# State-space scan with the input factor moved from B's table to C's table, and a reordered prologue

### Which function is being tuned?

```python
mod = t @ Wm + bm                     # t = cond; six tables of 128 features
shift_a, scale_a, gate_a, shift_ff, scale_ff, gate_ff = jnp.split(mod, 6, axis=-1)
u = _ln(y) * (1 + scale_a[:, None]) + shift_a[:, None]
Lam = Lam_re + 1j * Lam_im
Lam_bar = jnp.exp(Lam * jnp.exp(log_step))
B_bar = ((Lam_bar - 1.0) / Lam)[:, None] * (B_re + 1j * B_im)
Bu = jnp.einsum('bld,pd->blp', u, B_bar)
# xs[l] = Lam_bar * xs[l-1] + Bu[l]   (written as an associative scan over the steps)
a_y = 2.0 * jnp.einsum('blp,dp->bld', xs, C_re + 1j * C_im).real + D_diag * u
y = y + gate_a[:, None] * a_y
scale_c, shift_c = jnp.split(t @ Wc + bc, 2, axis=-1)
v = (_ln(y) * (1 + scale_c[:, None]) + shift_c[:, None]) * (1 + scale_ff[:, None]) + shift_ff[:, None]
out = y + gate_ff[:, None] * (jax.nn.gelu(v @ W1 + b1) @ W2 + b2)
```

### Which lines change?

The state is now kept without the factor q = (Lam_bar - 1)/Lam: B's table is B itself, turned and copied as soon as it has landed, and the table for odd steps is Lam_bar times it. The factor goes onto C's table: C is turned early and copied (cT), two scaled tables (same_q, other_q) are made from the parts of q with C's signs and factor 2, and two products with cT give the table that cT_pair takes. B and C are loaded once each instead of twice. In the prologue, TensorE turns B ahead of the second modulation, C ahead of the third, and does the early skip products before turning the first chunk; ScalarE copies gate_a's tables before the sine, the scaled unit tables for Lam_bar move to VectorE, and the load of the gelu table goes ahead of the second chunk's normalisation. On VectorE the state of the first pair goes ahead of the second chunk's mean, and the split of b2 comes later. In turn 2 of the pipeline gelu of the second hidden tile goes ahead of the normalisation, as it did in turn 1. GpSimd no longer waits for B's table before it makes the carry matrices.

```diff
@@ -234,15 +236,12 @@
             load_lam(Lam_re, 0, lam_landed)
             load_x(0)
             sp.dma_start(wmod[:, 2 * D:6 * D], Wm[:, 2 * D:6 * D]).then_inc(wmod_landed, 16)
-            for table, upper, lower in ((b_swapped, B_im, B_re), (b_parts, B_re, B_im)):
-                sp.dma_start(table[0:P, :], upper).then_inc(b_landed, 16)
-                sp.dma_start(table[P:R, :], lower).then_inc(b_landed, 16)
+            sp.dma_start(b_parts[0:P, :], B_re).then_inc(b_landed, 16)
+            sp.dma_start(b_parts[P:R, :], B_im).then_inc(b_landed, 16)
             load_x(1)
             sp.dma_start(wmod[:, 6 * D:8 * D], Wc).then_inc(wc_landed, 16)
-            sp.dma_start(c_parts[:, 0::2, :], C_re.rearrange("d (o p) -> d o p", o=1).broadcast_to([D, 2, P])) \
-              .then_inc(c_landed, 16)
-            sp.dma_start(c_parts[:, 1::2, :], C_im.rearrange("d (o p) -> d o p", o=1).broadcast_to([D, 2, P])) \
-              .then_inc(c_landed, 16)
+            sp.dma_start(c_parts[:, 0, :], C_re).then_inc(c_landed, 16)
+            sp.dma_start(c_parts[:, 1, :], C_im).then_inc(c_landed, 16)
             load_x(2)
             sp.dma_start(w1_sb[:, :], W1).then_inc(w1_landed, 16)
             sp.dma_start(w2_sb[:, :, :], W2.rearrange("(f k) d -> k f d", k=D)).then_inc(w2_landed, 16)
...
@@ -334,7 +333,6 @@
                 link(pool.tensor_tensor(re_im[:, :], re, im, ALU.mult), 1)
                 pool.tensor_tensor(lam_bar[:, 0, 1:2], re_sq[:, :], im_sq[:, :], ALU.subtract)
                 link(pool.tensor_tensor(lam_bar[:, 1, 1:2], re_im[:, :], re_im[:, :], ALU.add), 2)
-                pool.wait_ge(b_bar_ready, 1)
                 pool.tensor_tensor(carry_part[:, :, :], same_part[:, :].unsqueeze(1).to_broadcast(by_row),
                                    lam_bar[:, 0, :].unsqueeze(2).to_broadcast(by_row), ALU.mult)
                 link(pool.tensor_tensor(carry_part2[:, :, :], other_part[:, :].unsqueeze(1).to_broadcast(by_row),
...
@@ -462,11 +460,9 @@
             for k in range(4):
                 dve.memset(series_even[:, k:k + 1], SERIES[2 * k])
                 dve.memset(series_odd[:, k:k + 1], SERIES[2 * k + 1])
-            dve.memset(sign[:, :], 1.0)
             dve.memset(minus_sign[:, :], -1.0)
             link(dve.memset(c_sign[:, :], -2.0))
             for at in (0, 2 * P):
-                dve.memset(sign[at:at + P, :], -1.0)
                 dve.memset(minus_sign[at:at + P, :], 1.0)
                 ins = dve.memset(c_sign[at:at + P, :], 2.0)
             ins.then_inc(signs_ready, 1)
...
@@ -531,15 +527,16 @@
             note(dve.tensor_scalar(power_m1, power, -1.0, None, ALU.add))
             link(dve.reciprocal(inv_norm2, norm2))
             note(dve.scalar_tensor_tensor(s1, s2[:, 1:2], f4, s2[:, 0:1], ALU.mult, ALU.add))
-            note(dve.tensor_tensor(ratio_re, lam_re, inv_norm2, ALU.mult))
-            link(dve.tensor_tensor(ratio_im, lam_im, inv_norm2, ALU.mult))
+            note(dve.scalar_tensor_tensor(ratio_re, lam_re, inv_norm2, c_sign[:, :], ALU.mult, ALU.mult))
+            link(dve.scalar_tensor_tensor(ratio_im, lam_im, inv_norm2, c_sign[:, :], ALU.mult, ALU.mult))
             note(dve.scalar_tensor_tensor(decay, s1, f_power, power, ALU.mult, ALU.add))
             link(dve.scalar_tensor_tensor(decay_m1, s1, f_power, power_m1, ALU.mult, ALU.add))
 
 
+
             sin, sin_half = sines[:, 0:1], sines[:, 1:2]
             half_sq, cos, cos_m1, num_re, t1, t2 = (cell() for _ in range(6))
-            q_re, minus_q_im, signed_q_im = (cell() for _ in range(3))
+            c_q_re, c_minus_q_im = c_q[:, 0:1], c_q[:, 1:2]
             lam_bar_re, lam_bar_im = lam_bar[:, 0, 0:1], lam_bar[:, 1, 0:1]
             dve.wait_ge(sines_ready, 1)
             note(dve.tensor_tensor(half_sq, sin_half, sin_half, ALU.mult))
...
@@ -548,18 +545,20 @@
             note(dve.tensor_scalar(cos, half_sq, -2.0, 1.0, ALU.mult, ALU.add))
             note(dve.tensor_scalar(cos_m1, half_sq, -2.0, None, ALU.mult))
             dve.wait_ge(lam_bar_ready, 1)
+            dve.wait_ge(other_ready, 1)
+            dve.tensor_scalar(other_turned[:, :], other_all[0:R, :], lam_bar_im[0:R, :], None, ALU.mult) \
+               .then_inc(turned_ready, 1)
+            dve.wait_ge(chain, count["chain"])
+            dve.tensor_tensor(lam_bar_re, decay, cos, ALU.mult).then_inc(lam_bar_ready, 1)
+            note(dve.scalar_tensor_tensor(num_re, decay_m1, cos, cos_m1, ALU.mult, ALU.add))
             note(dve.tensor_tensor(t1, lam_bar_im, ratio_im, ALU.mult))
             link(dve.tensor_tensor(t2, lam_bar_im, ratio_re, ALU.mult))
-            dve.tensor_tensor(lam_bar_re, decay, cos, ALU.mult).then_inc(lam_bar_ready, 1)
-            link(dve.scalar_tensor_tensor(num_re, decay_m1, cos, cos_m1, ALU.mult, ALU.add))
-            link(dve.scalar_tensor_tensor(minus_q_im, num_re, ratio_im, t2, ALU.mult, ALU.subtract))
-            note(dve.tensor_scalar(signed_q_im, minus_q_im, sign[:, :], None, ALU.mult))
-            note(dve.scalar_tensor_tensor(q_re, num_re, ratio_re, t1, ALU.mult, ALU.add))
-            dve.wait_ge(b_landed, 4 * 16)
-            dve.wait_ge(chain, count["chain"])
-            link(dve.tensor_scalar(b_bar_part[:, :], b_swapped[:, :], signed_q_im[0:R, :], None, ALU.mult))
-            dve.scalar_tensor_tensor(b_bar[:, :], b_parts[:, :], q_re[0:R, :], b_bar_part[:, :],
-                                     ALU.mult, ALU.subtract).then_inc(b_bar_ready, 1)
+            dve.wait_ge(lam_bar_ready, 2)
+            dve.wait_ge(ident_ready, 1)
+            dve.tensor_scalar(same_turned[:, :], ident[0:R, 0:R], lam_bar_re[0:R, :], None, ALU.mult) \
+               .then_inc(turned_ready, 1)
+            dve.scalar_tensor_tensor(c_minus_q_im, num_re, ratio_im, t2, ALU.mult, ALU.subtract).then_inc(q_ready, 1)
+            dve.scalar_tensor_tensor(c_q_re, num_re, ratio_re, t1, ALU.mult, ALU.add).then_inc(q_ready, 1)
 
             def low_w1():
                 dve.wait_ge(w1_hi_ready, 1)
...
@@ -682,13 +681,12 @@
 
             scale_input(0)
             raw1(1)
+            state(0, 0)
             mean1(1)
-            state(0, 0)
             raw_stats_of(0, 2, [0, 1])
             state(0, 1)
             raw_stats_of(0, 2, [2, 3])
             mean1(2)
-            split_b2()
             gate_state(0)
             add_state(0)
             raw2(0)
...
@@ -700,6 +698,7 @@
             raw_stats_of(0, 3, [0, 1, 2])
             state(1, 1)
             scale_input(2)
+            split_b2()
             raw_stats_of(0, 3, [3])
             mean1(3)
             gate_state(1)
...
@@ -797,48 +796,54 @@
             act.wait_ge(modT_in_psum, 1)
             nc.scalar.copy(shift1T[:, :], p_y[0][:, 0:NB])
             nc.scalar.activation(scale1T[:, :], p_y[0][:, NB:2 * NB], ACT.Identity, bias=1.0).then_inc(modT_ready, 1)
+            act.wait_ge(bT_odd_zeroed, 1)
+            act.wait_ge(bT_plain_in_psum, 1)
+            nc.scalar.copy(bT_odd[:, 1, :], p_y[1][:, even]).then_inc(bT_ready, 1)
+            nc.scalar.copy(bT[:, even], p_y[1][:, even]).then_inc(bT_ready, 1)
+            act.wait_ge(mod_b_in_psum, 1)
+            nc.scalar.copy(gate_a[:, :], p_h[0][:, 0:D])
+            nc.scalar.copy(shift_ff[:, :], p_h[0][:, D:2 * D])
+            nc.scalar.copy(d_rows[:, :], p_h[0][:, 2 * D:3 * D]).then_inc(gate_a_ready, 1)
             act.wait_ge(angles_ready, 1)
             nc.scalar.activation(sines[:, :], angles[:, :], ACT.Sin).then_inc(sines_ready, 1)
             act.wait_ge(d_col_landed, 16)
             nc.scalar.activation(d_diag[:, :], ident[:, :], ACT.Identity, scale=d_col[:, :]).then_inc(d_diag_ready, 1)
+            act.wait_ge(cT_plain_in_psum, 1)
+            nc.scalar.copy(cT[:, :], p_y[0][0:R, 0:D]).then_inc(cT_plain_ready, 1)
             norm1(0)
-            act.wait_ge(lam_bar_ready, 2)
-            act.wait_ge(other_ready, 1)
-            nc.scalar.activation(other_turned[:, :], other_all[0:R, :], ACT.Identity, scale=lam_bar[0:R, 1, 0:1]) \
-              .then_inc(turned_ready, 1)
-            nc.scalar.activation(same_turned[:, :], ident[0:R, 0:R], ACT.Identity, scale=lam_bar[0:R, 0, 0:1]) \
-              .then_inc(turned_ready, 1)
-            act.wait_ge(mod_b_in_psum, 1)
-            nc.scalar.copy(gate_a[:, :], p_h[0][:, 0:D])
-            nc.scalar.copy(shift_ff[:, :], p_h[0][:, D:2 * D])
-            nc.scalar.copy(d_rows[:, :], p_h[0][:, 2 * D:3 * D]).then_inc(gate_a_ready, 1)
             act.wait_ge(mod_c_in_psum, 1)
             nc.scalar.activation(scale_ff[:, :], p_h[1][:, 0:D], ACT.Identity, bias=1.0)
             nc.scalar.activation(scale_c[:, :], p_h[1][:, 2 * D:3 * D], ACT.Identity, bias=1.0)
             nc.scalar.copy(shift_c[:, :], p_h[1][:, 3 * D:4 * D]).then_inc(ff_tables_ready, 1)
+            act.wait_ge(b1_in_psum, 1)
+            nc.scalar.copy(b1_col[:, :], p_y[0][:, D:D + NF])
             act.wait_ge(bT_in_psum, 1)
```

(102 more changed lines are left out.)

### Where does the old version spend its time?

The page is one execution under the profiler, slowest core; times in us unless marked ns, Lnnn a source line. Parts: engine busy times, 40 slices in busy tenths (PEclk is TensorE's granted clock), DMA queues, the critical chain, the costliest instruction groups (busy, mean ns, idle before and its releaser), DMA issues.

```text
span 103.5 us, 2070 instructions
## 1 busy us (share of the span) xinstructions
PE 96.7 (93%) x669; PEld 84.0 (81%) x669; DVE 77.5 (75%) x303; ACT 54.5 (53%) x121; POOL 65.2 (63%) x118
## 2 busy tenths in 40 slices
PE   3997989999999999999789999999999999999990
PEld 3894479798596989788678898989798989888990
DVE  5298886998798899999379977976695489908062
ACT  0602939794285233882777295649547352373700
POOL 2976478645974998799979897896949704000000
PEclk9999999999999999999999999999999999999999
DMA  1678991000000000200200020002001100020202
GB/s 34 146 213 212 330 306 59 6 3 0 3 0 0 0 6 3 101 0 0 101 6 0 0 101 0 0 0 103 5 0 41 60 0 0 9 101 0 101 25 76
DMA packets 4889, 5.57 MB, mean 54 GB/s; under 512 B 1160, under 2 KB 2702, under 8 KB 4879
## 3 DMA queue, kind: packets, MB, share of 16 engines
q1 hardware_dynamic: 4460, 5.25, 15.7%
q10 hardware_dynamic: 290, 0.20, 0.7%
q0 software_dynamic: 128, 0.00, 0.1%
HBM read 3.35 MB, written 2.10 MB: 53 GB/s over the span
## 4 chain that ended last, share of the span: by engine, by line
PE 71%; DVE 12%; POOL 8%; ACT 3%; issue 3%; POOLq 0%; DVEq 0%
PE p_y L1021 20%; PE p_h L986 6%; PE p_t L867 6%; PE p_h L987 5%; PE p_h L990 5%; PE p_h L983 4%; PE p_bc L949 3%; DVE raw_stats L450 3%; POOL rstd L289 3%; PE p_bc L903 3%; PE p_bc L920 2%; PE p_bc L921 2%; PE p_bc L962 2%; PE p_bc L871 2%; PE p_bc L1021 2%
## 5 line engine op out<-in xcount | busy, mean ns | idle before, releaser
L790 ACT ACTIVATE h<-p_h,b_col 128x512 f32<-128x512 f32 x32 | 21.7, 685 | 28.0 <-PE p_h L990 24.3
L1021 PE MATMUL p_y<-w_sb,h 128*128 128x128 f32 x232 | 30.6, 277 | 1.0 <-ACT h L790 1.0
L1021 PEld LDWEIGHTS p_y<-w_sb,h 128*128 128x128 f32 x232 | 28.1, 192 | 1.8 <-ACT h L790 1.5
L289 POOL TENSOR_TENSOR rstd<-var_eps,minus_half 128x4 f32<-128x4 f32 x16 | 16.8, 1048 | 0.2
L765 ACT ACTIVATE n<-x_sb,norm_bias,rstd 128x128 f32<-128x128 f32 x32 | 13.2, 483 | 1.0 <-POOL norm_bias L294 1.0
L986 PE MATMUL p_h<-v_hi,w_lo 128*128 128x512 f32 x28 | 12.3, 439 | 0.0
L987 PE MATMUL p_h<-v_hi,w_hi 128*128 128x512 f32 x28 | 11.0, 394 | 0.0
L990 PE MATMUL p_h<-v_lo,w_hi 128*128 128x512 f32 x28 | 11.0, 394 | 0.0
L775 ACT ACTIVATE n<-y,norm_bias,rstd 128x128 f32<-128x128 f32 x20 | 8.2, 482 | 2.7 <-POOL norm_bias L294 2.7
L321 POOL TENSOR_TENSOR skip<-skip_part,x_shifted 128x512 f32<-128x512 f32 x6 | 7.6, 1274 | 2.1 <-DVE w L638 1.3
L283 POOL TENSOR_SCALAR var_eps<-mean_var 128x4 f32<-128x4 f32 x16 | 3.8, 240 | 8.1 <-DVE mean_var L457 7.5
(11 more groups left out here) (224 smaller groups left out, 200.9 us busy)
## 6 DMA issues: line engine op xcount, KB each, us to landing
x_sb<-in_x_dram SPq DMA_DIRECT2D x8, 256.0 KB, 4.7
out_dram<-y SPq DMA_DIRECT2D x7, 256.0 KB, 2.0
w_sb<-in_L_cond_W_dram SPq DMA_DIRECT2D x2, 256.0 KB, 4.5
wmod<-in_L_cond_Wm_dram SPq DMA_DIRECT2D x1, 256.0 KB, 3.5
out_dram<-y SPq DMA_DIRECT2D x4, 64.0 KB, 1.5
wmod<-in_L_cond_Wm_dram ACTq DMA_DIRECT2D x1, 128.0 KB, 2.4
wmod<-in_L_cond_Wc_dram SPq DMA_DIRECT2D x1, 128.0 KB, 3.1
cond_sb<-in_cond_dram ACTq DMA_DIRECT2D x1, 64.0 KB, 1.9
```

What stands on the lines that cost most here:

```text
L289: pool.tensor_tensor(rstd[k][:, c, :], var_eps[k][:, c, :], minus_half[:, :], ALU.pow) \
L790: nc.scalar.activation(h[:, c % 2, f, :], p_h[f % 2][:, :], ACT.Gelu_apprx_tanh, bias=b1_col[:, f:f + 1]).then_inc(h_ready, 1)
L1021: ins = pe.matmul(ff_bank[:, j * D:(j + 1) * D], h[:, c % 2, f, j * NB:(j + 1) * NB], w2_sb[:, f, :], start=False, stop=ends)
```

### How long did it take before?

| | |
|---|---|
| median of 3 | 106.39 us (106.22 to 106.63) |
| profiled execution | 105.23 us, span 103.5 us |
| TensorE busy | 96.7 us, 93% of the span |
| VectorE busy | 77.5 us, 75% |
| GpSimd busy | 65.2 us, 63% |
| ScalarE busy | 54.5 us, 53% |
| granted TensorE clock | 1.0 |
| chain that ended last, by engine | TensorE 71%, VectorE 12%, GpSimd 8%, ScalarE 3%, issue 3% |

### What happened to the run time?

Change in run time: +1.2%.

The changed kernel took 107.27 us (median of 7, 106.53 to 107.51) against 106.16 us (7 runs, 105.94 to 106.63): a ratio of 1.0118 with a 95% interval of 1.0083 to 1.0152. It is slower by 1.1 us; 2.0 us faster was forecast.

The account below looks back on a forecast made before the run. TensorE was taken to bound the kernel, running nearly without a gap. Prologue 1.1 us (1.4 less some 0.3) plus turn 2's 0.9 us made 2.0 us, so 104.4 us from 106.39, range 103.5 to 105.7.

Parts of the forecast that it names:

- The prologue: Up to the first output product: 1.09 + 0.26 + 0.5 - 0.44 = 1.4 us gained, 1.1 us counted.
- a deduction: Prologue: some 0.3 us of gain expected lost, as the second chunk's normalisation moves up less than the first output.
- The first two terms: Prologue: early skip products (1.09 us) and turning C and b1 (0.26 us) move into TensorE's wait for ScalarE.
- The third term: Prologue: copying B's even table before the chunk exists takes away most of TensorE's 0.5 us wait for that copy.
- The new products for C's table: Prologue: two added products cost about twice 0.22 us, 0.44 us in the sum.
- Turn 2: Pipeline turn 2: second gelu ahead of the normalisations removes nearly all of TensorE's 1.0 us wait; 0.9 us counted.
- The way to the other side: Prologue: ScalarE's queue 2 us late delays first output and turns about 1 us net, to 107.4 us; slower 0.06.

### Why was the prediction wrong?

The change made the kernel slower by 1.1 us where 2.0 us faster was forecast. The main cause has two parts. In the prologue (the work up to the first output product), TensorE had no wait for the first normalised chunk in seven of the eight executions that were profiled (one each of both kernels and of six variants of them), so work moved ahead of that chunk had nothing to fill, while the work that the change adds for B's and C's tables cost its full length: net about 0.66 us lost, an estimate from the traces. And VectorE's split of b2, moved late, holds back GpSimd: 0.43 us. That is 1.09 us of the 1.1 us measured (interval 0.9 to 1.6 us).

One sum shows that nothing else is missing behind the prologue. VectorE's first gating (the first output times gate_a) starts right behind the first output product. In every profiled execution the time is the start of that gating plus 86.5 to 86.6 us in the three kernels whose split of b2 is not late (105.23 less 18.65 us in the kernel before), and plus 87.0 us in the five in which it is (106.97 less 19.95 us in the changed one). By this sum the medians put the first gating about 0.7 us later than before, 20.3 us against 19.6 us, which agrees with the 0.66 us.

- **The prologue: 1.4 us of gain, 1.1 us after a deduction.** The forecast took the 1.09 us of skip products, 0.26 us of turning C and b1 and a 0.5 us wait for the copy of B's table out of the time, because TensorE waited for the first normalised chunk and the moved work was to lie in that wait. The first two terms, 1.35 us, are the step that failed first. Even in the trace that the forecast read, the wait was too short for them: TensorE turned that chunk in 1.29 us, against 0.60 us where the chunk is ready, so it held about 0.7 us. And in that trace a pair of products of 128 columns came down from 0.43 to 0.22 us at about 5.5 us. In the seven other traces, two of them with TensorE's order of before up to that point, it stays at 0.43 us until somewhere between 9.3 and 12 us. Then TensorE has no wait ahead of the chunk, and the order of its work there hardly matters: with the skip products moved alone, the old kernel went from 106.20 to 106.00 us, with an interval that holds no change, and the stretch from the third modulation (TensorE's last group of products for the tables made from cond) to the first output product got 0.2 us shorter, not 1.09 us. The third term came true: the 0.5 us wait stands also in both slow-starting traces of the old order and in none of the changed one.
- **The new products for C's table: 0.44 us.** They took 0.64 us. Making them twice lengthened that stretch by 0.46 us and the time by 0.5 to 0.7 us, so work added here lies wholly on the path. From the end of the first modulation (9.34 us in both traces) to the end of the first output product it lasts 10.49 us with the old order and b2 split late; there the second modulation ran slow throughout (0.85, 0.85 and 0.43 us for what lasts 0.43, 0.43 and 0.22 us at the fast rate: 1.05 us too much), which leaves 9.44 us. In the changed kernel it lasts 10.59 us, with slow products too; with the sine put back alone, where they were fast from about 9.3 us on, 10.10 us. So the new order costs about 0.66 us, an estimate across executions. About 0.5 us of it is spent ahead of the end of the third modulation: B's turning (0.21 us), the two products behind it (0.63 in place of 0.43 us) and C's turning (0.11 us). Behind that it is 0.17 us longer (6.78 against 6.61 us), although the turnings of B and C (0.31 us) and the 0.5 us wait have gone from there: the products for C's table add 0.64 us, and the other products of the stretch together take about 0.3 us more. The forecast gave a price to the products for C's table alone.
- **Turn 2: 0.9 us of gain.** The forecast saw TensorE wait 1.0 us for a gelu that stood behind four normalisations, and swapped them. The wait went, and one of 1.2 us came directly behind it: TensorE's next products need a state that VectorE makes behind w_part, and w_part needs the same normalisations. With the swap undone, the stretch from the first gating to the products with C's table in turn 2 is 34.99 us, with it 34.98 us, so it gained nothing. The step that failed is taking a wait's length for its worth without asking what the engine would wait for next; that state was in the trace of before, and ended less than 0.1 us ahead of TensorE's products there.
- **No term for the split of b2.** The forecast mentioned the line in no sum. Moved to a place where GpSimd works on a tile of 512 columns, it takes 0.84 us in place of 0.28 us, the statistics behind it come 1 us late, and GpSimd, which idles only twice more on the way to turn 2 (1.3 and 0.6 us), passes 0.43 us of it on. Alone in the old kernel, the late split lengthens the stretch from the first gating to turn 2 from 34.58 to 35.01 us; moved behind those statistics in the changed kernel, it shortens it from 34.98 to 34.52 us and the time from 107.27 to 106.82 us.
- **The way to the other side: 107.4 us by a late queue of ScalarE.** The time came out there (107.27 us), but not by that. ScalarE's sine does come 1 us late, since it now stands behind copies that wait for TensorE's second modulation. With the sine put back alone the kernel took 107.12 us, and the stretch from the third modulation to the first output product kept its length (6.78 and 6.77 us). The waits of TensorE in the changed kernel hold none for ScalarE, and behind the first gating nothing but the late split made it longer. That the time met this figure was chance.

No execution of the new order in which TensorE was fast early has a trace, so what the order is worth there stays open. Single executions of 105.23 and 105.34 us, among twelve each of the kernels with the sine or the swap put back (107.12 and 107.32 us in the median), may be such. By the sum above their first gating would start at about 18.2 to 18.3 us, ahead of the 18.65 us of the old order's early execution, a gain of some 0.4 us; this is an estimate and was not shown.

The Trainium skill, TensorE: Matmul & The Clock Gate, Part 1, says that TensorE starts at 1.2 GHz and goes to 2.4 GHz, and that the point varies from run to run because what sets it is not reset when a kernel starts. The durations of 0.43 and 0.22 us agree with two such levels, while the granted clock of all these stretches reads 1.00. The page puts the variation at about 500 ns either way; here the point lies anywhere from about 5.5 to 12 us, and the measurement decides.

### What carries over to other kernels?

Where a kernel's start depends on TensorE's speed, one trace is one draw: look first at what the same early product lasts in it, and price a reordering of the prologue in a slow start too, where TensorE has no gaps to fill. Work that is moved into a wait gains at most the length of that wait, here 0.7 us for 1.35 us of work. Before a wait is counted as a gain, follow the next instruction of the waiting engine to what it needs; here both hung on the same normalisation. And a small operation that is moved "out of the way" is to be priced by what stands behind it in its queue and by what other engines do at the new place.

### What did the runs show of the hardware?

- The same pair of 128-column products takes 0.43 us up to a point between 9.3 and 12 us in seven profiled executions, and 0.22 us from about 5.5 us on in one, with the same instructions up to there; the granted clock reads 1.00 in both. Between the earliest and the late case the first output product of the old prologue order moves from 18.63 to 19.83 us.
- An operation of VectorE on a single partition (1x128, two inputs) takes 0.28 us in the kernel before, where GpSimd was idle when it started, and 0.84 us while GpSimd runs a 128x512 addition; it ended at 28.46 us, 0.14 us behind GpSimd's end at 28.32 us. The Trainium skill, SBUF — State Buffer, section Who interferes with whom, says that VectorE and GpSimd share a pair of ports as an exclusive lock, so that the later one blocks. The trace agrees: VectorE's operation, issued second, lasted until GpSimd's was done, however small it is.
